# First FFN of a fused two-layer block: where plain fp32 products end and products of rounded parts begin, and how the scan steps spread over the units

## The edit

Units 0 to 3 stay plain. Units 4 to 13 take gate and up as products of rounded parts and down as a plain product, with the down weights copied aside by ScalarE (`w_down`) and only 512 of the 768 weight columns rounded and subtracted. Units from 14 on are as before. The scan step is left out beside units 8 and 12, so the scan of the second half ends beside unit 13 instead of 11; the steps after it (`TURN`, `MOVE`) follow one or two units later. The ring of six weight slots now starts at piece 4.

```diff
-WIDE_PIECES = 18
+WIDE_PIECES = 30
 AHEAD = 4
-WHOLE = 12
-WHOLE_SLOTS = 8
+TURN, MOVE = 4, 8
+WHOLE, PLAIN = 4, 14
+PAUSED = (8, 12)
 EARLY_ROUTES = 2
...
-        for i in range(WHOLE_SLOTS):
+        for i in range(WHOLE):
...
+        w_down = []
+        for i, part in enumerate(("w0_hi", "w1_hi", "w2_hi", "w3_hi", "u_sb", "delta_u")):
+            top[0] = region_of[part] + 4 * 2 * WIDTH
+            w_down.append(place(f"w_down{i}", [P, WIDTH]))
...
         def slot_of(p):
-            n = p - WHOLE
             if p >= FFN1_PIECES:
                 return p - FFN1_PIECES
-            return (n + SPLIT) % (SPLIT + MORE_SPLIT) if n < WIDE_PIECES else (n - WIDE_PIECES) % SPLIT
+            return (p - WHOLE + 2) % (SPLIT + MORE_SPLIT) if p < WIDE_PIECES else (p - WIDE_PIECES) % SPLIT
...
+        def plain(u):
+            return u < PLAIN
+
+        def mixed(p):
+            return WHOLE <= p < PLAIN
+
         def nth_split(p):
             return p - WHOLE + 1
 
         def nth_pair(u):
-            return u - WHOLE + 1
+            return u - PLAIN + 1
+
+        def stepping(u):
+            return u not in PAUSED
+
+        def step_at(u):
+            return u + AHEAD - sum(v <= u for v in PAUSED)
...
-            def down_whole(u):
+            def down_plain(u):
                 first = u == first_of(0, 0)
-                w = w_whole[u % WHOLE_SLOTS]
+                if whole(u):
+                    w = w_whole[u][:, 2 * WIDTH:]
+                else:
+                    w = w_down[split_slot[piece_of[u]]]
                 at.wait_ge("hid", u + 1)
                 for i in range(WH):
                     b = acc_banks(4)[i]
                     ps = take(b, ("acc_copy", 2)) if first else bank[b]
-                    last = e.matmul(ps[:, :], w[:, 2 * WIDTH + i * P:2 * WIDTH + (i + 1) * P], hidden_whole[u % 3][:, :],
-                                    start=first, stop=False)
+                    last = e.matmul(ps[:, :], w[:, i * P:(i + 1) * P], hidden_whole[u % 3][:, :], start=first, stop=False)
                 last.then_inc(sem("down"), 1)
 
...
-                frees = (("silu", u + 1), ("hid_lo", nth_pair(u)))
+                frees = (("silu", u + 1), ("hid", u + 1) if plain(u) else ("hid_lo", nth_pair(u)))
...
-                if whole(u):
-                    down_whole(u)
+                if plain(u):
+                    down_plain(u)
                     return
...
-                n = u + AHEAD
-                if n <= DS + 1:
+                n = step_at(u)
+                if stepping(u) and n <= DS + 1:
                     y_sum(1, n - 2)
-                if n == DS + 5:
+                if n == DS + TURN:
                     transition(3, 5)
                     transition(3, 6)
-                if n in (DS + 6, DS + 7):
-                    transition(3, n - DS + 1)
-                if n == DS + 9:
+                if n in (DS + TURN + 1, DS + TURN + 2):
+                    transition(3, n - DS + 6 - TURN)
+                if n == DS + MOVE:
                     transition(3, 11)
                 if FFN0_CHUNKS + 1 <= u <= FFN0_CHUNKS + 7:
                     transition(4, u - FFN0_CHUNKS - 1)
...
+                elif split_before[p] is None and split_slot[p] < 2:
+                    at.wait_ge("down", 2 * split_slot[p] + 2)
                 elif split_before[p] is None:
-                    at.wait_ge("down", 1 + max(w for w in range(WHOLE) if w % WHOLE_SLOTS // 2 == split_slot[p]))
+                    for i in range(2):
+                        at.wait_ge(f"fold_stored{i}", 16 * KV_HEADS // 2)
                 if split_before[p] is not None:
                     at.wait_ge(*piece_freed[split_before[p]])
-                copy(w_split[split_slot[p]][0][:, 0:n], w_raw[r][:, 0:n], "w_hi")
+                hi = w_split[split_slot[p]][0]
+                if mixed(p):
+                    e.activation(w_down[split_slot[p]][:, :], w_raw[r][:, 2 * WIDTH:], ACT.Copy)
+                    n = 2 * WIDTH
+                copy(hi[:, 0:n], w_raw[r][:, 0:n], "w_hi")
 
             def round_x(k, w):
...
             def round_hidden(u):
-                if whole(u):
+                if plain(u):
...
-                if n % 2 == 0 and n + 2 < DS:
+                if stepping(u) and n % 2 == 0 and n + 2 < DS:
                     scan_decay(1, n + 2)
...
                 g, h = gated_of(u)[:, :], bank[gate_up_banks(u)[1]][:, :]
-                if whole(u):
+                if plain(u):
...
-                if n < DS:
+                if stepping(u) and n < DS:
                     scan_state(1, n)
                     scan_drive(1, n + 1)
...
-                if n < DS:
+                if stepping(u) and n < DS:
                     scan_read(1, n)
...
-                n = pieces[p].shape[-1]
+                n = 2 * WIDTH if mixed(p) else pieces[p].shape[-1]
...
-                    at.wait_ge("down", p - WHOLE_SLOTS + 1)
-                    if p >= SPLIT:
-                        for i in range(2):
-                            at.wait_ge(f"fold_stored{i}", 16 * KV_HEADS // 2)
-                    load(w_whole[p % WHOLE_SLOTS][:, :], pieces[p], f"ld_whole{p % WHOLE_SLOTS}")
+                    load(w_whole[p][:, :], pieces[p], f"ld_whole{p}")
```

More of the change, by code:

```diff
@@ L631, in gate_up_whole @@
             def gate_up_whole(u):
-                w = w_whole[u % WHOLE_SLOTS]
-                at.wait_ge(f"ld_whole{u % WHOLE_SLOTS}", 16 * (u // WHOLE_SLOTS + 1))
+                w = w_whole[u]
+                at.wait_ge(f"ld_whole{u}", 16)
                 at.wait_ge("xt_whole", WH)
@@ L1895, in _ @@
                     find_x_shift(3)
-                if n == DS + 5:
+                if n == DS + TURN:
                     rest_x(3, 0)
                     rest_x(3, 1)
-                if n == DS + 7:
+                if n == DS + TURN + 2:
                     find_eight(3)
                     weigh_eight(3)
-                if n == DS + 9:
+                if n == DS + MOVE:
                     move_route(3)
@@ L2391, in _ @@
             for u in range(U0):
-                n = u + AHEAD
-                load_routes(u + 3, 2 if n > DS + 9 else 1)
+                n = step_at(u)
+                load_routes(u + 3, 2 if n > DS + MOVE else 1)
                 if u in split_in0:
                     fetch(split_in0[u] + 2)
-                if n < DS:
+                if stepping(u) and n < DS:
                     load_c(1, n + 3)
-                if n + 1 < DS:
+                if stepping(u) and n + 1 < DS:
                     load_b(1, n + 4)
-                if n == DS + 9:
+                if n == DS + MOVE:
                     store_route(3)
```

## The program it belongs to

```python
x = x + ssm(ctx, layernorm(x))        # state-space scan over 16 states (DS = 16)
x = x + ffn0(layernorm(x))            # 32 experts of width 96, top 8 by softmax; below
x = x + cross_attention(layernorm(x), ctx, mask)
x = x + ffn1(layernorm(x))            # 2 shared chunks and 16 experts, top 2

# ffn0, all experts computed and masked
g = jnp.einsum('th,eih->tei', x, w_gate_proj)
u = jnp.einsum('th,eih->tei', x, w_up_proj)
h = jax.nn.silu(g) * u
h = h * masked_w[:, :, None]
out = jnp.einsum('tei,ehi->th', h, w_down_proj)

# one state of ssm, for all channels e and times l
state = state * dA + (d_t * u_t)[..., None] * B_t[:, None, :]
y_t = jnp.einsum('ben,bn->be', state, C_t)
```

## Where the time went without the edit

| | |
|---|---|
| median of 3 runs | 677.19 us (675.23 to 679.55) |
| profiled execution | 677.79 us, its span 676.0 us |
| TensorE (PE) busy | 618.8 us, 92% |
| VectorE (DVE) busy | 490.7 us, 73% |
| ScalarE (ACT) busy | 405.9 us, 60% |
| GpSimd (POOL) busy | 295.8 us, 44% |
| first plain FFN matmul, last | 106.9 us, 179.4 us |
| unit 14's first matmul | 193.62 us |
| masked product of unit 0 (VectorE) starts | 118.95 us |

### One profiled run, no edit

The page is one execution under the profiler, slowest core; times in us unless marked ns, Lnnn a source line. Parts: engine busy times, 40 slices in busy tenths (PEclk is TensorE's granted clock), DMA queues, the critical chain, the costliest instruction groups (busy, mean ns, idle before and its releaser), DMA issues.

```text
span 676.0 us, 11079 instructions
## 1 busy us (share of the span) xinstructions
PE 618.8 (92%) x3712; PEld 508.6 (75%) x3712; DVE 490.7 (73%) x1050; ACT 405.9 (60%) x830; POOL 295.8 (44%) x296
## 2 busy tenths in 40 slices
PE   6667659999999999999999999999999998899994
PEld 2355444555576788888888999999989988789983
DVE  5999998999986655646447766667759784785464
ACT  3886665665136544545457787777867768654441
POOL 1456520000334334445437656665645688540404
PEclk9679988999999999999999999999999999999998
DMA  6587853767744363554318623223211112255744
GB/s 198 181 294 228 291 187 116 204 203 204 179 125 148 105 187 118 155 156 157 125 48 277 222 90 138 86 79 118 71 32 32 56 64 86 79 173 158 217 141 125
DMA packets 58135, 98.90 MB, mean 146 GB/s; under 512 B 7000, under 2 KB 26976, under 8 KB 58080
## 3 DMA queue, kind: packets, MB, share of 16 engines
q1 hardware_dynamic: 56544, 94.00, 44.1%
q0 software_dynamic: 1536, 4.20, 1.9%
HBM read 78.51 MB, written 19.66 MB: 145 GB/s over the span
## 4 chain that ended last, share of the span: by engine, by line
PE 61%; DVE 22%; ACT 7%; issue 6%; POOL 1%; DMA 1%; DVEq 0%; POOLq 0%; SPq 0%; ACTq 0%
PE bank L99 17%; PE bank L100 16%; PE bank L101 16%; DVE state L1506 9%; PE bank L855 3%; DVE read_out L1516 3%; PE bank L943 3%; ACT bank L1054 2%; PE bank L907 1%; DVE u_sb L1432 1%; ACT probs L1303 1%; DVE bank L1794 1%; DVE head_out_lo L1423 1%; DVE x_tok L1530 1%; POOL back L2188 1%
## 5 line engine op out<-in xcount | busy, mean ns | idle before, releaser
L2110 POOL TENSOR_TENSOR w_lo<-w_raw,w_hi 128x768 fp32r<-128x768 f32 (+1 forms) x70 | 113.0, 1615 | 171.8 <-ACT w_hi L1018 169.0
L99 PE MATMUL bank<-xt_hi,w_hi 128*128 128x512 f32 x224 | 90.9, 406 | 0.3 <-DVE hidden_lo L1423 0.3
L100 PE MATMUL bank<-xt_lo,w_hi 128*128 128x512 f32 x224 | 88.3, 394 | 0.0
L101 PE MATMUL bank<-xt_hi,w_lo 128*128 128x512 f32 x224 | 88.3, 394 | 0.0
L1018 ACT ACTIVATE w_hi<-w_raw 128x768 fp32r<-128x768 f32 (+1 forms) x70 | 52.1, 745 | 56.3 <-PE bank L101 44.9
L1303 ACT ACTIVATE probs<-scores,row_min 128x256 f32<-128x256 f32 x128 | 63.8, 501 | 17.4 <-DVE row_min L1924 17.4
L2217 POOL TENSOR_TENSOR probs<-probs,row_scale 128x512 f32<-128x512 f32 x64 | 66.7, 1042 | 5.0
L1924 DVE CUSTOM_DVE_ANT_0 scores<-bank,mask_bias 128x256 f32<-128x256 f32 x128 | 48.8, 420 | 17.3 <-PE bank L101 17.2
L547 PEld LDWEIGHTS bank<-identity,read_out 128*128 128x128 f32 x272 | 35.0, 156 | 31.2 <-DVE read_out L1516 19.2
L1018 ACT ACTIVATE probs_t_hi<-bank 128x512 fp32r<-128x512 f32 x64 | 38.3, 598 | 32.6 <-PE bank L855 32.3
L547 PE MATMUL bank<-identity,read_out 128*128 128x128 f32 x272 | 40.9, 301 | 15.2 <-DVE read_out L1516 12.6
(11 more groups left out here) (256 smaller groups left out, 1849.3 us busy)
## 6 DMA issues: line engine op xcount, KB each, us to landing
w_raw<-in_ffn_w SPq DMA_DIRECT2D x38, 384.0 KB, 3.4
b_rows<-bc_scratch SPq DMA_DIRECT2D x32, 256.0 KB, 4.9
c_rows<-bc_scratch SPq DMA_DIRECT2D x32, 256.0 KB, 4.0
w_raw<-fold_scratch SPq DMA_DIRECT2D x32, 256.0 KB, 2.9
experts<-in_ffn_w SPq DMA_DIRECT2D x16, 384.0 KB, 4.1
route_bc<-route_scratch SPq DMA_DIRECT2D x31, 192.0 KB, 3.4
slots_scratch<-nothing SPq DMA_DIRECT2D x2, 2944.0 KB, 13.1
slots_in<-slots_scratch SPq DMA_DIRECT2D x22, 256.0 KB, 2.9
```

Of the source, the lines that this page charges most:

```text
L99: e.matmul(out, w_hi, m_hi, start=first, stop=False)
L100: e.matmul(out, w_hi, m_lo, start=False, stop=False)
L101: return e.matmul(out, w_lo, m_hi, start=False, stop=last)
L2110: e.tensor_tensor(lo[:, 0:n], w_raw[(p - WHOLE) % RAW][:, 0:n], hi[:, 0:n].bitcast(F32), ALU.subtract).then_inc(sem("w_lo"), 1)
```

## On the chip

Change in run time: +0.44%.

The changed kernel takes 680.96 us (median of 26 runs, 679.64 to 685.62), the kernel before 678.33 us in the same series (26 runs, 674.28 to 680.5). The ratio is 1.0044, 95% interval [1.003, 1.0058]: slower by 0.44%, about 3 us.

The account below looks back on a forecast made before the run. It took TensorE and VectorE as both full in the first twelve units. VectorE's collisions start TensorE's unit 14 2.7 us later, up to +5 with scan sums; taken as +2.5, giving 679.5 us, likely between 672.5 and 685.

Parts of the forecast that it names:

- its own +2.5: Whole kernel: net loss taken from +2.7 to +5 us, as some pieces fall into paused units or beside masked products.
- The mechanism it named: Nearly every scan unit: a weight remainder on GpSimd falls into VectorE's scan and stretches it, from 2.28 to 3.90 us before.
- What TensorE saves: Units 4 to 11 change four products each, -5.1 us; units 12 and 13 two the other way, +0.6; alone 4.5 us gained.
- 672 us for no meetings beyond those of before: Opposite case for the whole kernel: no GpSimd collisions with VectorE beyond those of the kernel before, 672 us.
- What VectorE pays: Scan units: eleven remainders moved into the scan's time, three before; ten cost up to 10.7 us, one wide one 1.6.
- nine tenths of all that were counted: VectorE's line up to unit 13's hidden product: about nine tenths of the collisions counted, 11 us, giving 196.3.
- two thirds of 1.6 us: Scan units: cost of each of ten colliding pieces, scaled from a piece that stretched the scan by 1.6 us.
- How the delay reaches TensorE: Unit 14: TensorE can start only when VectorE's line reaches 196.3, where it did at 193.62 before; +2.7 us.
- up to 5: Behind unit 14's start: two scan sums sliding behind it raise the +2.7 us to as much as +5.
- Gives nothing back: After unit 14's delayed start: TensorE is full and recovers none of the delay.
- The rivals: Other theories of the loss: TensorE's clock low in two stretches, or two paused units delaying the scan's end; no chances given.

## Review

### Why the prediction was right

The forecast was 679.5 us, 2.3 us above the 677.19 known then (its own +2.5 would make 679.7), with 70% on a change within 1%. It came out at 680.96, slower by 0.44% [0.3%, 0.58%]. The mechanism it named is the one the runs show; that the size came so near is in part luck, as told below.

**The main cause** is that GpSimd's subtractions of weight parts stop VectorE when they meet its scan, drive or read-out instruction, each of which reads both operands from SBUF, and VectorE was already full in this stretch. In the trace these three kinds of instruction took 12.6 us more than when nothing met them, against 4.9 us in the kernel before, and TensorE, full before, stood waiting for VectorE. The changed kernel with the same subtractions, only released so that most of them run beside VectorE's two masked products (the products of the hidden unit with the up product and with the route weight), takes 673.57 us with 5.1 us of such extra time, 0.64% [0.42%, 0.86%] under the kernel before, where the change as made is 0.44% over it. The meetings beyond those of the kernel before thus cost 1.1%, about 7 us, and the rest of the change gains about 4 us. The other way round, eight such subtractions added to the kernel before cost 7.0 us (684.13 against 677.17 us) when released at a scan's end, and 1.1 us of span when most fell beside the masked products.

The Trainium skill, page "SBUF — State Buffer", section "Who interferes with whom", says that a VectorE instruction with two SBUF inputs contends with a GpSimd instruction that reads SBUF, and that one SBUF input alone, outside the 2-port perf modes, does not contend. The Trainium skill, same page, section "SBUF: two separate sides", says that whichever of the two starts first gets the shared port pair for its whole instruction. The traces agree: 2.25 us against 1.20 for a drive product that met a remainder of 512 columns, 0.69 us as always for a masked product with one operand in PSUM. No run moved an operand of one of these instructions from one memory to the other, so that the operands' place decides is argued from which instructions were held up and not shown by itself.

**What TensorE saves** was put at 4.5 us: plain products take 0.86 us, products of rounded parts 0.70. The kernel with the subtractions beside the masked products, in which TensorE was full again (84.0 us of 84), gained 0.64%, 4.3 us (2.8 to 5.8 by its interval). Right within that. The forecast's 672 us for no meetings beyond those of before compares with its 673.57.

**What VectorE pays** was put at 11 us of meetings, about nine tenths of all that were counted; three of them had cost the kernel before 4.9 us in the same units. That gave 196.3 us, named as unit 13's hidden product but by its terms the end of unit 12's, where unit 13's first masked product starts; it started at 196.32 (196.32 - 118.95 - 11 x 5.78 - 2 x 1.33 = 11.1 us of meetings, where 5.78 is a unit with a scan step and 1.33 one without). One meeting was sized at two thirds of 1.6 us, 1.07; full meetings took 1.03 to 1.08 for 512 columns, 0.50 for 256 and 0.22 for 128. The parts of the 11 us came out otherwise, and their agreement is luck: the ten pieces of 512 columns were to cost nine tenths of 10.7, 9.6 us, and cost 7.6, because only five met in full; one piece of 768 was to cost 1.4, and three of them cost 3.5.

**How the delay reaches TensorE** was wrong in its detail. The step said that unit 14 could start only when VectorE had reached that point, 2.7 us later than before. Its gate product needs no such wait and started at 192.79 us, before the 193.62 of the old kernel; only its up product waited, 2.02 us, until 196.46. After that wait the clock was low for some 2.5 us of matmuls (0.43 us each in place of 0.23, about 1.7 us lost with the down product), which no term of the sum held. A scan sum and a plain down product that now stand behind unit 14 took 1.1 us more than what stood there before. Unit 15 then started at 202.06 us in place of 198.09, 4.0 us later, and unit 16 another 1.2 us later with the second scan sum, where the forecast had "up to 5".

**"Gives nothing back"**, the step that TensorE is full behind unit 14 and keeps the whole delay, was wrong too. The old kernel had two waits of TensorE on VectorE, 0.30 and 0.84 us, at 213 and 217 us; the changed one has one of 0.21 us there, on ScalarE. So the 5.2 us at unit 16 had become about 4 us by 240 us of the span. The forecast took 2.5 us of a local 2.7 to 5 by expecting some remainders to fall where they cost nothing, which its nine tenths had already allowed for. The size came out near, about 3 us, but for another reason: the local loss was 5.2 us, and part of it was given back. That is luck.

**The rivals.** The clock alone doesn't explain the loss. The mean granted clock of an execution had the same median, 0.971 in the changed kernel and 0.969 in 20 executions of the kernel before. The early stretch of low clock (0.63 in 113 to 120 us) is as low, 0.58, in the kernel that took 673.57 us. The late one followed the 2.02 us wait, and that kernel has neither. The two pauses don't explain the loss either: with them taken out the kernel took 682.62 us and was not faster, with the full clock in its trace. How many of the 3 us come from the low clock after a wait of TensorE in each single execution stays open; in the one traced it was about 1.7 us.

### What to carry to other kernels

Before work is given to an idle GpSimd, look at what VectorE does in the same stretch: if it is full and its instructions read both operands from SBUF, each GpSimd subtraction that meets them costs VectorE most of its length (here 1.05 us for one of 1.27). The same GpSimd work cost nothing beside VectorE instructions with an operand in PSUM (0.69 us with it and without); one semaphore wait that puts it there turned a loss of 0.44% into a gain of 0.64%. And a saving on one engine is worth only what the other full engine leaves of it.

### What was not expected of the hardware

- The order of issue decides who waits: a subtraction of 128x512 took GpSimd 1.27 us alone, and 2.16 to 3.15 us when a drive product or scan was already running; VectorE's next two-SBUF instruction then lost about 1.05 us.
- The same amount of GpSimd work cost 1.1 or 6.5 us of span by its place alone. In the kernel before, the end of the silu happened to lie where the extra work was nearly free. In the changed kernel the remainders are released by ScalarE's rounding, and five of the ten of 512 columns were issued while a scan ran, so that the drive product behind it was held up.
- One stop of TensorE of 2.02 us was followed by matmuls at about half pace (0.43 us a step against 0.23; granted clock 0.62 in 196 to 199 us, so for part of it the lower of the two levels, 1.2 GHz and not 2.4). The kernel without pauses had longer stops in the same place (3.35 us at 190 to 193.5) and kept the full clock behind them in its trace. These two traces don't show why the clock fell in one and not in the other.
